# Attention weights of a graph network read from PSUM instead of from an SBUF copy

**Profile.** One profiled execution on the slowest core, in us unless ns is written; L12 is line 12 of the kernel. 1 busy time (PEld: TensorE's weight loads), 2 busy tenths in 40 slices (PEclk: granted clock), 3 DMA queues, 4 the chain that ended last, 5 costly groups with the idle time before them and its releaser, 6 DMA issues.

```text
span 6470.6 us, 170540 instructions
## 1 busy us (share of the span) xinstructions
PE 4658.5 (72%) x33358; PEld 3972.0 (61%) x33359; DVE 4967.9 (77%) x14638; ACT 4069.0 (63%) x10772; POOL 4216.8 (65%) x4619
## 2 busy tenths in 40 slices
PE   7766666697666666976666679766666797666676
PEld 6656555576655665766665567665555676655663
DVE  6677777776777777777777777777777778777777
ACT  3466666645666666456666654666666547666665
POOL 1577777526777775277777743777777347777774
PEclk9888888898888888988888889888888898788877
DMA  6433333353333333533333335333333353333332
GB/s 219 145 108 106 107 107 107 89 237 108 107 107 107 107 106 99 235 100 107 107 107 107 108 119 216 101 107 107 107 107 107 140 195 102 106 106 107 106 107 61
DMA packets 305707, 782.53 MB, mean 121 GB/s; under 512 B 105615, under 2 KB 138740, under 8 KB 304532
## 3 DMA queue, kind: packets, MB, share of 16 engines
q0 software_dynamic: 196080, 535.69, 28.4%
q1 hardware_dynamic: 109092, 241.62, 9.9%
HBM read 572.56 MB, written 195.88 MB: 119 GB/s over the span
## 4 chain that ended last, share of the span: by engine, by line
PE 29%; DVEq 22%; issue 18%; DVE 17%; POOL 7%; DMA 4%; ACT 2%; ACTq 1%; POOLq 0%; SPq 0%
DVEq L1475 7%; POOL rows L567 7%; DVEq L1465 6%; PE ps L705 5%; PE ps L867 4%; PE ps L900 4%; DMA rows<-table,idx_now 3%; PE ps L905 3%; PE ps L729 3%; DVEq L287 3%; PE ps L716 3%; PE ps L699 2%; DVE prod L1459 2%; DVE oh L1352 2%; DVE wmsg L1436 1%
## 5 line engine op out<-in xcount | busy, mean ns | idle before, releaser
L567 POOL DMA_INDIRECT rows<-table,idx_now x4085 | 3958.6, 969 | 1383.4 <-issue 1140.2
L1017 ACT ACTIVATE prod<-iota_n,dloc 128x128 bf16<-128x128 f32 x6240 | 1983.4, 389 | 21.0 <-issue 1.8
L899 PE MATMUL ps<-zeros,identb 128*128 128x132 bf16 x2080 | 517.6, 249 | 1441.2 <-DVE wmsg L1436 1207.9
L867 PE MATMUL ps<-qn,ohT 128*128 x8320 | 1446.1, 328 | 81.3 <-issue 62.8
L867 PEld LDWEIGHTS ps<-qn,ohT 128*128 128x128 f32 x8320 | 1266.7, 232 | 161.5 <-issue 143.4
L899 PEld LDWEIGHTS ps<-zeros,identb 128*128 128x128 bf16 x2080 | 226.6, 109 | 1615.1 <-issue 1478.9
L1022 ACT ACTIVATE ohf<-prod,ones 128x512 f32<-128x512 bf16 x1040 | 750.6, 722 | 717.2 <-PE ps L905 630.1
L900 PE MATMUL ps<-wmsg,ohf 128*128 128x132 f32 x4160 | 1122.4, 358 | 0.0
L905 PE MATMUL ps<-wmsg,ohf 128*128 128x132 f32 x4160 | 979.2, 324 | 0.0
L1432 DVE TENSOR_TENSOR wmsg<-rows,weight 128x512 f32<-128x512 f32 x980 | 680.1, 694 | 332.9 <-issue 308.0
L1459 DVE TENSOR_TENSOR prod<-ps,rows 128x512 f32<-128x512 f32 x1040 | 715.1, 688 | 259.1 <-DMA rows<-table,idx_now 126.2
(11 more groups left out here) (169 smaller groups left out, 5582.5 us busy)
## 6 DMA issues: line engine op xcount, KB each, us to landing
table<-rows SPq DMA_DIRECT2D x245, 768.0 KB, 3.3
stage<-table SPq DMA_DIRECT2D x8320, 1.0 KB
rows<-table,idx_now POOLq DMA_INDIRECT x4085
rows<-in_node_type SPq DMA_DIRECT2D x5, 2613.0 KB, 10.6
rows<-stage SPq DMA_DIRECT2D x65, 128.0 KB
rows<-in_node_type SPq DMA_DIRECT2D x5, 512.0 KB, 4.4
out<-h SPq DMA_DIRECT2D x3, 704.0 KB
idx_row<-row_of SPq DMA_DIRECT2D x65, 0.5 KB
```

The costliest lines, as they stand in the source:

```text
L567: pool.indirect_dma_start(out=rows[:, slot, j, :], out_offset=None, in_=table, in_offset=bass.IndirectOffsetOnAxis(ap=idx_now[:, half, c:c ...
L867: last = pe.matmul(ps[:, 2 + b, j * P:(j + 1) * P], ohT[:, b, j, :], qn[:, at(ts[j]), :].rearrange("p a c -> p (a c)"), start=True, stop=True)
L899: pe.matmul(bank[:, AW:2 * AW], identb[:], zeros[:], start=True, stop=True)
L1017: act.activation(squares[:, turn % 2, j * P:(j + 1) * P], iota_n[:], ACT.Square, bias=dloc[:, at(4 * q + j)], scale=-1.0)
```

**Starting point.**

| what | value |
|---|---|
| median of 3 runs | 6473.26 us (6470.94 to 6478.1) |
| span of the profiled execution | 6470.6 us |
| PE busy | 4658.5 us (72%) |
| DVE (VectorE) busy | 4967.9 us (77%) |
| ACT (ScalarE) busy | 4069.0 us (63%) |
| POOL (GpSimd) busy | 4216.8 us (65%) |
| gathers, L567 on POOL | 4085 of 969 ns, 3958.6 us; idle before them 1383.4 us |
| weighting, L1432 on DVE | 980 of 694 ns |

**Task.**

```python
k, q, v = typed_linear(x, ntype, Wk), ...          # per node, by node type
kw = typed_linear_heads(k[src], etype, att)        # per edge, by edge type
a = sum(kw * q[dst], -1) * pri[:, etype].T / sqrt(HD)
ae = exp(a - segment_max(a, dst)[dst])
w = ae / segment_sum(ae, dst)[dst]
m = typed_linear_heads(v[src], etype, msg) * w[:, :, None]
h = typed_linear(segment_sum(m, dst), ntype, Wa)
return h * alpha + x * (1 - alpha)
```

**Modification.** The SBUF buffer `weight` goes. Its name becomes a view of 256 columns of PSUM bank 1, two halves of 128; the last piece of the softmax transposes a block's exponents into the half of its parity. The copy to SBUF is dropped, and VectorE's multiplication and its small copy of the weights to `wmsg` read the view. The fade product moves 128 columns on. In the tail TensorE waits for VectorE's weighting before pieces 0, 1 and 3.

```diff
+        weight = ps[:, 1, P:3 * P].rearrange("p (b c) -> p b c", b=2)
...
-        weight = sb("weight", [P, 2, P])
...
                     if k == 3:
                         hold(pe, s_sme, l * BLOCKS + n + 1)
-                        pe.transpose(ps[:, 1, P:2 * P], aT[:], ident[:])
-                        pe.matmul(ps[:, 1, 2 * P:2 * P + H], ones[0:H, :], fade4[:, 1, :],
+                        pe.transpose(weight[:, par, :], aT[:], ident[:])
+                        pe.matmul(ps[:, 1, 3 * P:3 * P + H], ones[0:H, :], fade4[:, 1, :],
                                   start=True, stop=True).then_inc(s_smp, 1)
...
                 def tail():
 
+                    pe.wait_ge(s_wm, l * QUADS + REST + 1)
                     softmax_piece(0, FINAL, FINAL % 2)
                     sum_group(REST, 0)
+                    pe.wait_ge(s_wm, l * QUADS + REST + 2)
                     softmax_piece(1, FINAL, FINAL % 2)
                     sum_group(REST + 1, 1)
                     softmax_piece(2, FINAL, FINAL % 2)
+                    pe.wait_ge(s_wm, l * QUADS + REST + 3)
                     softmax_piece(3, FINAL, FINAL % 2)
...
                     if k == 3:
-                        dve.tensor_copy(weight[:, par, :], ps[:, 1, P:2 * P])
                         dve.scalar_tensor_tensor(
-                            out=fade[:], in0=ps[:, 1, 2 * P:2 * P + H],
+                            out=fade[:], in0=ps[:, 1, 3 * P:3 * P + H],
```

**Estimate beforehand.** The prediction took GpSimd's row gathers to bound the edge phase, with VectorE close behind. From 6473 us it took 5 for the dropped copy, added 2.5 for tails and took 35 for shorter gathers: 6435 us, range 6395 to 6470.

**Effect.** The edit saved 1.2% of the run time.

The changed kernel takes 6398.74 us (6393.92 to 6400.92, 4 runs) against 6472.1 us (6466.98 to 6478.1, 4 runs) for the kernel before on the same chip: a ratio of 0.9883, 95% interval 0.987 to 0.9897, so 73 us faster.

What follows compares the result with a forecast made beforehand.

Steps and rivals of the forecast that it cites:

- GpSimd paces the edge phase: Edge phase: GpSimd, issuing the row gathers, sets the pace; 4085 gathers of 969 ns plus gaps, 5.2 of 6.47 ms.
- The small copy within SBUF holds the gathers up: Edge phase: VectorE's small weight copy from SBUF to SBUF delays GpSimd's gathers, 1.33 against 0.94 us; from PSUM it does not.
- Two thirds of the gathers' excess of 78 us, 52 us, taken out by the change: Gathers: excess over 950 ns is 78 us; turning 1040 small copies into PSUM reads removes two thirds, 52 us.
- Only 35 of these 52 us reach the end, as VectorE is nearly as full: Edge phase: of 52 us saved in gathers, 35 us shorten the kernel because VectorE is nearly as full as GpSimd.
- 5 us for the copy that is dropped: VectorE, once per block: dropping the 291 ns copy, 130 times, 38 us busy, gains 5 us given its waits.
- The multiplication and the small copy cost no more from PSUM: VectorE: reading weights from PSUM, the multiplication stays at 0.69 us and the small copy at 0.2 us.
- The tail's waits cost 2.5 us: Five tails: the transpose waits for the multiplication before it, 0.5 us each, +2.5 us.
- The other side, PSUM reads that cost VectorE 60 ns each with the gathers still slow: Edge phase rival: gathers stay slow, PSUM weight reads cost 60 ns more, twice in 1040 groups, half exposed: 6530 us; slower 0.09.

**Why the forecast had the direction, but the wrong instruction and half the size.**

**The main cause.** VectorE's multiplication of the gathered rows with the weights read both its inputs from SBUF. A gather that GpSimd began at least 0.06 us after it was held until it had ended: in a variant with this operand in SBUF, one that began 0.06 us behind such a multiplication took 1.44 us in place of 0.95. With the weights in PSUM the multiplication has one SBUF input, and the gathers' mean fell from 969 to 949 ns over 4085 gathers, 81 us. GpSimd sets the pace of the edge phase, so 73 us reached the end. With the multiplication alone reading PSUM the kernel took 6407.9 us; with the small copy alone reading PSUM it took 6486.3 us and the gathers' mean was 971 ns, against 6472.9 us for the kernel before beside them.

The Trainium skill, "SBUF — State Buffer", section "Who interferes with whom", states that a VectorE instruction with two SBUF inputs contends with a GpSimd instruction that reads SBUF. If the gather, which takes its indices from SBUF, counts as such an instruction, the multiplication's second operand should matter and the score product, with one input in PSUM, should not; the trace of the kernel before agrees (gathers with the multiplication running 0.14 us after their start were 79.1 us over 0.946 us in sum, the 431 with the score product there were not over in sum). The same section infers that `tensor_tensor`, the operation of this multiplication, does not hold up the descriptors of a DMA issued by GpSimd; here gathers beside it took up to 1.47 us in place of 0.95, and the measurement decides.

The same page, section "A bandwidth-pool intuition that's wrong", describes, for a DMA issued by GpSimd beside a VectorE copy, a wait until VectorE's instruction has ended, plus some 115 ns, and not a slowing in proportion; the trace agrees with the form, as the 237 gathers of the kernel before that began at least 0.06 us after a multiplication, with it running 0.14 us on, all ended 0.81 to 0.82 us after it.

**GpSimd paces the edge phase: right.** Inside the five edge phases 3988 of the 4080 gaps between gathers were at most 0.31 us before the change and 3984 after it, so GpSimd hardly ever waited. The gathers' busy time fell by 81.4 us, their idle time rose by 5.9, and the span fell by 71.5.

**The small copy within SBUF holds the gathers up: wrong.** This is the step that failed first. It rested on one long gather in which the copy ran and a short one in which a copy out of PSUM ran at the same place. The chain of waits that was read shows pieces of instructions, and the multiplication that ran from 2035.21 to 2035.90, across the long gather's start, was left out of the comparison. The copy follows the multiplication each time, so the two always occur together. With the small copy read from SBUF and the multiplication from PSUM, the longest gather was 1166 ns against 1467.

**Two thirds of the gathers' excess of 78 us, 52 us, taken out by the change: too small.** The excess was sized well: 81 us were recovered. The share was given to the small copy, which held no gather; that the multiplication's operand moved to PSUM in the same edit, and made the forecast's direction right, was luck. The multiplication was behind 79 of the 94 us that the gathers took over 0.946 us each.

**Only 35 of these 52 us reach the end, as VectorE is nearly as full: wrong.** Of 81 us, 76 shortened the edge phases and 73 arrived in the kernel's time, nine tenths. Most of the missing size comes from this and the step before. VectorE had room: with 37.9 us of idle copying put back into the changed kernel the time was 6398.5 us against 6398.7.

**5 us for the copy that is dropped: too much, but small.** Taking the copy out of the kernel before, with the weights set to one in its place, left it at 6475.1 us against 6472.9, a ratio of 1.0003 (0.9993 to 1.0013).

**The multiplication and the small copy cost no more from PSUM: right.** 687 against 694 ns, and 167 against 195.

**The tail's waits cost 2.5 us: near in sum, but by two errors that cancel.** In the second layer's tail VectorE's first softmax piece now waits for TensorE's transpose, where it had not waited (timeline of VectorE, the changed kernel):

```profile
2501.65 0.69 DVE L1500 TENSOR_TENSOR wmsg<-rows,ps 128x512 f32<-128x512 f32 x1
2502.25 0.17 DVE L1504 COPY wmsg<-ps 128x16 f32<-128x16 f32 x1
2503.20 0.20 DVE L1371 COPY seg_now<-seg_cap 128x129 bf16<-128x129 bf16 x1 [0.78 <-PE ps L838]
...
2517.03 0.43 DVE L1511 TENSOR_TENSOR acc<-acc,ps 128x264 f32 x1 [1.30 <-PE ps L908]
```

The kernel before, at the same instructions:

```profile
2531.80 0.69 DVE L1498 TENSOR_TENSOR wmsg<-rows,weight 128x512 f32<-128x512 f32 x1
2532.41 0.17 DVE L1502 COPY wmsg<-weight 128x16 f32<-128x16 f32 x1
2532.49 0.19 DVE L1368 COPY seg_now<-seg_cap 128x129 bf16<-128x129 bf16 x1
...
2545.78 0.43 DVE L1509 TENSOR_TENSOR acc<-acc,ps 128x264 f32 x1 [0.46 <-PE ps L905]
```

From the tail's first multiplication to its last addition this layer took 32.07 us before (2531.80 to 2563.87) and 33.47 us after (2501.65 to 2535.12): 1.4 us, where 0.5 us was forecast. The tails of the first four layers were 0.8 to 1.5 us longer each, 5.1 us together. The last layer's was 2.3 us shorter, which the forecast had not counted, so the five tails cost 2.8 us. There GpSimd adds the residual beside VectorE's weighting, and before the change both of VectorE's instructions were much longer beside it:

```profile
6356.74 2.79 POOL L580 TENSOR_TENSOR h<-h,qn 128x1024 f32<-128x1024 f32 x1
```

```profile
6357.25 2.31 DVE L1502 COPY wmsg<-weight 128x16 f32<-128x16 f32 x1
6360.61 1.78 DVE L1498 TENSOR_TENSOR wmsg<-rows,weight 128x512 f32<-128x512 f32 x1
```

After the change no copy in the tails took over 0.17 us and no multiplication over 0.69. That this is why the last tail became shorter was not tried by itself.

**The other side, PSUM reads that cost VectorE 60 ns each with the gathers still slow: did not happen.** Both of its conditions fell.

**What to carry to other kernels.**

Where GpSimd issues the transfers and sets the pace, look at the spread of its gathers, not at their mean: here the median stayed at 946 ns, and the loss stood in a tail up to 1467 ns. For each long one, see which VectorE instruction was running at its start, whether it is long enough for the loss, and whether the gather's end keeps a constant distance to that instruction's end. Instructions that always follow each other keep such a distance both; changing one operand at a time tells them apart. Then move one of two SBUF inputs to PSUM where the data comes from TensorE anyway; here the removal of the copy was worth nothing and the changed operand 65 to 73 us.

**What was not expected of the hardware.**

A gather is held only if the multiplication began before it and is still running some 0.13 us after its start. In the whole execution before the change, 237 gathers began at least 0.06 us after a multiplication that was still running 0.14 us on, and all 237 were held. In 219 others the multiplication was running at the same point but had begun at most 0.04 us before the gather, or after it; they lost 0.03 us together. Of the 37 in between, 33 were held. A multiplication that begins together with a gather or later costs it nothing and is hardly held itself: in the edge phase the longest was 767 ns, the median 692.

With the small copy it is the other way round: where the two collide, VectorE waits and the gather does not. In the kernel with only the multiplication from PSUM, the small copy within SBUF, by line, and one of the long ones in the timeline:

```profile
L1442 DVE COPY wmsg<-weight_s x980: 160/169/419, 293.2 to 6276.5; 128x16 f32<-128x16 f32 x196
```

```profile
1561.44 0.95 POOL L568 DMA_INDIRECT rows<-table,idx_now  x1 [0.31 <-issue]
...
1561.99 0.40 DVE L1442 COPY wmsg<-weight_s 128x16 f32<-128x16 f32 x1
```

The copy takes 0.40 us inside a gather of the usual 0.95 us and both end at 1562.39. It depends on where the copy begins: 181 copies of this kernel began 0.55 to 0.70 us into a gather and took 216 to 394 ns, while the 273 that began in a gather's first 0.50 us took at most 205 ns. In the changed kernel, where it reads PSUM, no such copy took over 171 ns. The Trainium skill, "SBUF — State Buffer", section "SBUF: two separate sides", says that an fp32 copy within SBUF and GpSimd lock each other out of a shared port pair, and that whichever starts first keeps it. This trace shows the case in which GpSimd came first, and it agrees only for the gather's later part, as the 273 copies were not locked out. With the multiplication, a gather that began second was locked out as the page says, and a multiplication that began second was not.

The kernel with the small copy in SBUF is 9 us slower than the one with both reads from PSUM and the large copy kept (6407.9 against 6398.5 us; the four executions of the one lie at 6406.1 to 6409.6, of the other at 6397.3 to 6402.8). In the two traces its edge phases are 6.7 us longer in sum and its tails 3.6 us. So 65 of the 73 us are the multiplication's operand, and some 9 us, by these few executions, the small copy's.

It remains open what the remaining excess is worth: of 1.7 us in the changed kernel's stretch from 1550 to 2450 us (durations in ns), 1.6 us belong to 21 gathers with one of two of the softmax's scans running 0.14 us after their start; these scans read two SBUF inputs as well. No kernel was run on that.
